# A routed expert layer: results weighted and added by the scatter itself, into two per-token sums

### Which function is being tuned?

```
w, eidx = top_k(masked_softmax(x @ gate), 4); w = w / sum(w)
out = sum over the 4 chosen experts e of  w[e] * (swiglu(x @ up[e]) @ down[e])
out = out + swiglu(x @ shared_up) @ shared_down
x = x + out
```

### What was edited?

A row of `xs` now carries the share in column `DIM + 1`; POOL writes it before each scatter of the attention stage, and for that `scatter(b, 0)` waits for `share_ready`. Column `DIM` holds the token's row, the same for its four choices, and is written once per four. `take` multiplies by the share. `store` adds into `x_sh` (even tiles, which already holds residual and shared result) or `yt` (odd tiles, one row per token, zeroed); it waits for the scatter two tiles before instead of its own. Four `y_sb` buffers take the place of three. The zero fill is one DMA of 2.2 MB and one of 128 KB. Layer 1 loads two rows per token and adds them with one TENSOR_TENSOR per block.

```diff
-NSTG_E, NXE, NDE, NYS = 4, 10, 4, 3
+NSTG_E, NXE, NDE, NYS = 4, 10, 4, 4
...
             done = TC * TOPK * b + n
-            pool.tensor_copy(xg[:, b % 2, c, DIM:DIM + 1].bitcast(mybir.dt.int32),
-                             ids[:, TC * b + c, k:k + 1]).then_inc(id_set, 1)
-            pool.wait_ge(id_set, done + 1)
+            if n == 0:
+                pool.wait_ge(share_ready, b + 1)
+            if k == 0:
+                pool.tensor_copy(xg[:, b % 2, c, DIM:DIM + 1].bitcast(mybir.dt.int32),
+                                 ids[:, TC * b + c:TC * b + c + 1]).then_inc(id_set, 1)
+            pool.tensor_copy(xg[:, b % 2, c, DIM + 1:DIM + 2], share[:, TC * b + c, k:k + 1]
+                             ).then_inc(id_set, 1)
+            pool.wait_ge(id_set, done + done // TOPK + 2)
...
-        for n in range(TOPK):
-            act.dma_start(yt[P + n * BATCH * SEQ:P + (n + 1) * BATCH * SEQ, :]
...
+        act.dma_start(yt.rearrange("(p r) d -> p r d", p=P),
+                      zero[:, 0:DIM].unsqueeze(1).broadcast_to([P, ROWS_X // P, DIM])
+                      ).then_inc(d_zero, 16)
+        act.dma_start(x_sh[0:P, :], zero[:, 0:DIM]).then_inc(d_zero, 16)
...
-                wait(dve, d_y, 16 * (r - NYS + 1))
-                nc.vector.tensor_copy(y_sb[:, r % NYS, :], p_y[:, 0:DIM]).then_inc(y_out, 1)
+                wait(dve, d_y[r % 2], 16 * ((r - NYS) // 2 + 1))
+                nc.vector.tensor_scalar(y_sb[:, r % NYS, :], p_y[:, 0:DIM],
+                                        xe[:, (NCH + r) % NXE, DIM + 1:DIM + 2], None, ALU.mult
+                                        ).then_inc(y_out, 1)
...
+            wait(pool, d_y[r % 2], 16 * (r // 2))
             pool.indirect_dma_start(
-                out=yt, out_offset=bass.IndirectOffsetOnAxis(ap=xe[:, (NCH + r) % NXE, DIM:DIM + 1].bitcast(mybir.dt.int32), axis=0),
-                in_=y_sb[:, r % NYS, :], in_offset=None).then_inc(d_y, 16)
-            pool.wait_ge(d_y, 16 * (r + 1))
+                out=(x_sh, yt)[r % 2],
+                out_offset=bass.IndirectOffsetOnAxis(
+                    ap=xe[:, (NCH + r) % NXE, DIM:DIM + 1].bitcast(mybir.dt.int32), axis=0),
+                in_=y_sb[:, r % NYS, :], in_offset=None, compute_op=ALU.add).then_inc(d_y[r % 2], 16)
...
         for n in range(2):
-            sp.wait_ge(E["d_sh"][n], 16 * (NCH // 2))
+            sp.wait_ge(E["d_y"][n], 16 * (NTILE // 2))
         x3_load(0)
         x3_load(1)
-        sp.wait_ge(E["d_y"], 16 * NTILE)
...
-        def comb(b, k):
+        def comb(b):
...
+            nc.vector.tensor_tensor(x3[:, b % NX3, :, :], x3[:, b % NX3, :, :], yg[:, b % 2, :, :], ALU.add
+                                    ).then_inc(S["x3_ready"], 1)
...
-                if u < 3 and blocks(t + 2):
-                    for k in ((0, 1), (2,), (3,))[u]:
-                        comb(t + 2, k)
+                if u == 2 and blocks(t + 2):
+                    comb(t + 2)
```

More of the change, by code:

```diff
@@ L131, in memory @@
                 ("rowid", [P, TC, NEXP]), ("rtop", [P, TC, 8]), ("same", [P, TC, TOPK, NEXP]),
-                ("slot", [P, NCH, TOPK], i32), ("share", [P, NCH, TOPK]), ("tab", [P, 2], i32), ("ids", [P, NCH, TOPK], i32), ("fill_i", [P, NEXP], i32),
+                ("slot", [P, NCH, TOPK], i32), ("share", [P, NCH, TOPK]), ("tab", [P, 2], i32), ("ids", [P, NCH], i32), ("fill_i", [P, NEXP], i32),
                 ("tab_f", [P, 82]), ("cnt_i", [P, NEXP], i32), ("jcol", [P, 1]))
@@ L159, in memory @@
                 ("ex", [P, 2, USUB, SEQ]), ("et", [P, 2, 4 * P]), ("k_st", [P, 2, 4, TC, SEQ]),
-                ("yg", [P, 2, TC, TOPK, DIM]), ("v_bd", [P, 2, TC, 2, H1, 32]),
+                ("yg", [P, 2, TC, DIM]), ("v_bd", [P, 2, TC, 2, H1, 32]),
                 ("osc", [P, TC, SUB * 16]), ("d", [P, TC, DIM]), ("sq", [P, TC * DIM]))
@@ L182, in attention_and_wkv @@
                       decay_h, gate_h, tri_h, base_h, jcol_h, ids_h, blank_h,
-                      x_mid, ctx_sum, ctx_total, xn_t, xs, yt):
+                      x_mid, ctx_sum, ctx_total, xn_t, xs, yt, x_sh):
     f32, f32r, bf16 = mybir.dt.float32, mybir.dt.float32r, mybir.dt.bfloat16
@@ L829, in scalar @@
         act.wait_ge(d_gate, 16 * 6)
-        for n in range(TOPK):
-            act.dma_start(yt[P + n * BATCH * SEQ:P + (n + 1) * BATCH * SEQ, :]
-                          .rearrange("(p r) d -> p r d", p=P),
-                          zero[:, 0:DIM].unsqueeze(1).broadcast_to([P, BATCH * SEQ // P, DIM])
-                          ).then_inc(d_zero, 16)
+        act.dma_start(yt.rearrange("(p r) d -> p r d", p=P),
+                      zero[:, 0:DIM].unsqueeze(1).broadcast_to([P, ROWS_X // P, DIM])
+                      ).then_inc(d_zero, 16)
+        act.dma_start(x_sh[0:P, :], zero[:, 0:DIM]).then_inc(d_zero, 16)
         body(1, False, False)
@@ L1308, in experts @@
     d_sh = [sem(f"d_sh{n}") for n in range(2)]
-    d_y = sem("d_y")
+    d_y = [sem(f"d_y{n}") for n in range(2)]
     d_pad = [sem(f"d_pad{n}") for n in range(2)]
@@ L1360, in rows @@
             wait(sp, et_split, q - NDE + 1)
-            wait(sp, d_y, 16 * (r - NXE + 1))
+            wait(sp, d_y[r % 2], 16 * ((r - NXE) // 2 + 1))
             if r < NEXP:
@@ L1382, in store_shared @@
             sp.wait_ge(sh_ready, ch + 1)
-            sp.dma_start(x_sh[ch * P:ch * P + P, :], x2e[:, ch % 2, :]).then_inc(d_sh[ch % 2], 16)
+            sp.dma_start(x_sh[P + ch * P:2 * P + ch * P, :], x2e[:, ch % 2, :]).then_inc(d_sh[ch % 2], 16)
         sp.wait_ge(A["wo_done"], 2 * NGRP * NBLK)
@@ L1669, in store @@
             if r == 0:
-                pool.wait_ge(A["d_zero"], 16 * (1 + TOPK))
+                pool.wait_ge(A["d_zero"], 16 * 3)
+                for n in range(2):
+                    pool.wait_ge(d_sh[n], 16 * (NCH // 2))
+            wait(pool, d_y[r % 2], 16 * (r // 2))
             pool.indirect_dma_start(
-                out=yt, out_offset=bass.IndirectOffsetOnAxis(ap=xe[:, (NCH + r) % NXE, DIM:DIM + 1].bitcast(mybir.dt.int32), axis=0),
-                in_=y_sb[:, r % NYS, :], in_offset=None).then_inc(d_y, 16)
-            pool.wait_ge(d_y, 16 * (r + 1))
+                out=(x_sh, yt)[r % 2],
+                out_offset=bass.IndirectOffsetOnAxis(
+                    ap=xe[:, (NCH + r) % NXE, DIM:DIM + 1].bitcast(mybir.dt.int32), axis=0),
+                in_=y_sb[:, r % NYS, :], in_offset=None, compute_op=ALU.add).then_inc(d_y[r % 2], 16)
         for r in range(NTILE):
@@ L1688, in layer1 @@
     ALU, ACT, AX = mybir.AluOpType, mybir.ActivationFunctionType, mybir.AxisListType
-    sh_blk = x_sh.rearrange("(i c p) d -> i p c d", c=TC, p=P)
+    sh_blk = x_sh[P:, :].rearrange("(i c p) d -> i p c d", c=TC, p=P)
     out_blk = out.rearrange("(i c p) d -> i p c d", c=TC, p=P)
-    yt_blk = yt[P:, :].rearrange("(i c p k) d -> i p c k d", c=TC, p=P, k=TOPK)
+    yt_blk = yt[P:, :].rearrange("(i c p) d -> i p c d", c=TC, p=P)
     sum_blk = summary.rearrange("(i c s) d -> i s c d", c=TC, s=2)
     (qk_w, v_w, wo_w, ffn_w, ident, ident16, mask1, rope_t, bd_mask, circ, gamma_r, beta_r, lam, lam_s,
-     neg_lam, rms_c, half1, sum_b, sum_t, sum_rows, wq_a, wq_b, wq_r, share) = (
+     neg_lam, rms_c, half1, sum_b, sum_t, sum_rows, wq_a, wq_b, wq_r) = (
         T[n] for n in """qk_w v_w wo_w ffn_w ident ident16 mask1 rope_t bd_mask circ gamma_r beta_r lam
-        lam_s neg_lam rms_c half1 sum_b sum_t sum_rows wq_a wq_b wq_r share""".split())
+        lam_s neg_lam rms_c half1 sum_b sum_t sum_rows wq_a wq_b wq_r""".split())
     sum_w, sum_cols = (T["sum_w0"], T["sum_w1"]), (T["sum_c0"], T["sum_c1"])
@@ L1787, in y_load @@
             wait(sp, S["x3_ready"], b - 1)
-            sp.dma_start(yg[:, b % 2, :, :, :], yt_blk[b]).then_inc(d_yg[b % 2], 16)
+            sp.dma_start(yg[:, b % 2, :, :], yt_blk[b]).then_inc(d_yg[b % 2], 16)
         def store(b):
@@ L2221, in norm_stats @@
                                     ).then_inc(VAR[n][0], 1)
-        def comb(b, k):
[L2224 to L2238, removed]
+        def comb(b):
+            dve.wait_ge(d_x3[b % 2], 16 * (b // 2 + 1))
+            dve.wait_ge(d_yg[b % 2], 16 * (b // 2 + 1))
+            nc.vector.tensor_tensor(x3[:, b % NX3, :, :], x3[:, b % NX3, :, :], yg[:, b % 2, :, :], ALU.add
+                                    ).then_inc(S["x3_ready"], 1)
         def norm1(b):
@@ L2367, in vector @@
         dve.wait_ge(A["s_set"], A_SET + 3)
-        for k in range(TOPK):
-            comb(0, k)
+        comb(0)
         norm1(0)
@@ L2462, in lay_out @@
     put("jcol", np.arange(P, dtype=np.float32).reshape(P, 1))
-    n = np.arange(BATCH * SEQ * TOPK, dtype=np.int32) + P
-    put("ids", n.reshape(NCH, P, TOPK).transpose(1, 0, 2))
+    put("ids", (np.arange(BATCH * SEQ, dtype=np.int32) + P).reshape(NCH, P).T)
     blank = np.zeros((P, XW), np.int32)
@@ L2509 @@
     x_mid = nc.dram_tensor("x_mid", (BATCH * SEQ, DIM), f32).ap()
-    x_sh = nc.dram_tensor("x_sh", (BATCH * SEQ, DIM), f32).ap()
```

(5 more changed lines are left out.)

### What did one profiled run look like?

The page is one execution under the profiler, slowest core; times in us unless marked ns, Lnnn a source line. Parts: engine busy times, 40 slices in busy tenths (PEclk is TensorE's granted clock), DMA queues, the critical chain, the costliest instruction groups (busy, mean ns, idle before and its releaser), DMA issues. The chain is left out here.

```text
span 1470.9 us, 25450 instructions
## 1 busy us (share of the span) xinstructions
PE 1150.6 (78%) x8276; PEld 970.3 (66%) x8338; DVE 954.6 (65%) x2322; ACT 564.7 (38%) x1990; POOL 489.1 (33%) x559
## 2 busy tenths in 40 slices
PE   6989898989898988557868777777378877788653
PEld 6879887878787878446757655665255655555431
DVE  5665777787877786786534344333277887878753
ACT  5424242424332423122423222222157765566541
POOL 1112122433343433333212222223233365544544
PEclk9999999999999999768979999999589998888875
DMA  5342001010101010335645322222410101000000
GB/s 176 103 140 105 30 8 37 24 45 24 45 24 37 31 37 20 99 116 160 183 127 171 85 75 75 75 78 82 149 37 30 38 15 51 16 8 15 8 22 22
DMA packets 70904, 96.48 MB, mean 66 GB/s; under 512 B 11752, under 2 KB 56264, under 8 KB 70648
## 3 DMA queue, kind: packets, MB, share of 16 engines
q1 hardware_dynamic: 55608, 67.05, 15.4%
q0 software_dynamic: 6912, 19.41, 3.4%
q10 hardware_dynamic: 8256, 8.39, 1.7%
HBM read 56.21 MB, written 38.61 MB: 64 GB/s over the span
## 5 line engine op out<-in xcount | busy, mean ns | idle before, releaser
L735 ACT ACTIVATE qk<-bank,b_col 128x256 f32<-128x256 f32 x256 | 107.2, 472 | 249.0 <-PE bank L511 230.9
L2085 ACT ACTIVATE ex<-bank,nmx 128x64 f32<-128x64 f32 x512 | 153.3, 335 | 94.9 <-DVE nmx L2280 86.2
L414 POOL TENSOR_TENSOR probs<-shifted,rowinv 64x512 f32<-64x512 f32 x64 | 71.0, 1109 | 275.0 <-DVE rowinv L907 206.1
L509 PE MATMUL bank<-xt_hi,w_hi 128*128 128x256 f32 x512 | 154.6, 302 | 8.8 <-DVE w_lo L871 4.9
L510 PE MATMUL bank<-xt_lo,w_hi 128*128 128x256 f32 x512 | 148.7, 290 | 0.0
L511 PE MATMUL bank<-xt_hi,w_lo 128*128 128x256 f32 x512 | 148.2, 290 | 0.0
L1671 POOL DMA_INDIRECT yt<-y_sb,xe x80 | 77.0, 962 | 211.5 <-DMA yt<-y_sb,xe 180.5
L1492 PE MATMUL bank<-down,act_t 88*128 x320 | 93.2, 416 | 49.4 <-DVE y_sb L1609 46.2
L1543 ACT ACTIVATE act_e<-bank 128x176 f32<-128x176 f32 x112 | 35.5, 317 | 241.4 <-PE bank L1438 241.2
L1851 POOL TENSOR_TENSOR k_bd<-k_st,bd_mask 128x512 f32<-128x512 f32 x64 | 69.2, 1082 | 175.6 <-PE bank L1966 141.2
L1609 DVE COPY y_sb<-bank 128x256 f32<-128x256 f32 x80 | 33.9, 424 | 131.9 <-DMA yt<-y_sb,xe 127.3
(11 more groups left out here) (296 smaller groups left out, 3224.1 us busy)
## 6 DMA issues: line engine op xcount, KB each, us to landing
xe<-xs SPq DMA_DIRECT2D x80, 136.0 KB, 2.4
yt<-zero ACTq DMA_DIRECT2D x4, 2048.0 KB, 16.1
yg<-yt SPq DMA_DIRECT2D x8, 1024.0 KB, 4.9
e_stage<-w_up SPq DMA_DIRECT2D x18, 352.0 KB
terms<-w_qkv SPq DMA_DIRECT2D x12, 512.0 KB, 4.9
down<-w_down SPq DMA_DIRECT2D x16, 176.0 KB
xs<-zero SPq DMA_DIRECT2D x17, 136.0 KB, 1.8
xin<-x SPq DMA_DIRECT2D x8, 256.0 KB, 3.0
```

Of the source, the lines that this page charges most:

```text
L414: pool.tensor_tensor(probs[r, :, SEQ * s:SEQ * s + SEQ], expd[r, :, :], rowinv[r, :].unsqueeze(2).broadcast_to([SEQ, TC * GH, SEQ]), ALU.m ...
L509: nc.tensor.matmul(out, l_hi, r_hi, start=start, stop=False, skip_group_check=True)
L735: ins = nc.scalar.activation(qk[:, par, hh, o, :], p_proj[hh % 2][:, o * TOK:o * TOK + TOK], ACT.Identity, bias=b_col[:, o, h:h + 1])
L2085: ins = nc.scalar.activation(ex[:, g % 2, j, :], p_s[g % 2][:, j * SEQ:j * SEQ + SEQ], ACT.Exp, bias=nmx[:, g % 2, j:j + 1], scale=SCALE1, ...
```

### How long did it take before?

| | us |
|---|---|
| median of 3 runs | 1482.86 (1481.78 to 1487.35) |
| profiled execution | 1472.69 |
| its span | 1470.9 |
| attention, to the last group | about 615 |
| shared expert and gate's tail | about 615 to 757 |
| routed tiles, first `y_sb` copy to last scatter landed | 756.85 to 1038.34 |
| layer 1 | 1038.34 to the end |

### Did it help?

The kernel now needs 3.8% less time.

The new kernel takes **1428.5 us** (median of 4, 1415.29 to 1429.47) against 1482.32 of the old one beside it. The ratio on record is 0.962, 95% interval 0.957 to 0.967 (the two medians alone give 0.964). The forecast was 1436. The profiled execution took 1428.95 us, its span 1427.1.

The account below looks back on a forecast made before the run. POOL's scatter was taken to bound the routed stage, with TensorE next. Terms -71.5 + 36.9 + 0.8 - 4.5 - 3.4 - 5 = -46.7 from 1472.69 gave 1426, plus a 10.2 offset 1436 us, range 1398 to 1496.

Parts of the forecast that it names:

- the period: Routed stage: time from scatter to scatter falls from 3.54 to 2.47 us with two in flight.
- L: Routed stage: one adding scatter's own time, 4.94 us, the plain 3.54 plus 1.4 for reading the target.
- my own rule: Routed stage: with two scatters in flight the period is the larger of 2.28 us and half of one scatter's time.
- The routed stage's sum: Routed stage: last scatter lands at 966.8 in place of 1038.34, -71.5 us.
- The share wait: Attention stage, six bodies: g_rstd 4.15 us late behind the scatters, 24.9 us, plus 12.0 of lost clock, together +36.9 us.
- Shared stage: Shared stage: four of the last 16 scatters gain a copy of 0.19 us, +0.8 us.
- Zero fill: ACT's queue: TensorE's stand for the qk copies goes, another of 2.5 us stays, -4.5 us, between -2 and -7.
- Layer 1: Head 8.65 to 5.25 us, -3.4; fewer DVE sums in six blocks, -5, between 0 and -11.
- The last step: Whole kernel: median of the runs lies 10.2 us above the profiled execution, as before, so 1426 becomes 1436 us.
- The read in series: Routed stage: target read wholly before the write, period 2.97, stage -36, total -11, 1472 us; chance 0.18.
- the adds one after another: Routed stage: one queue works adds off in turn, period 3.98, stage +33, total +58, 1541 us; chance 0.16.
- The hidden share wait: Attention stage: the wait for the share costs nothing after all, 1399 us; chance 0.09.

Follow-up runs that it names:

- the repeat: The new kernel itself, unchanged, measured once more on the same chip as two other versions: 1424.0 us, 0.963 of the old kernel.
- Experiments 1: New kernel with POOL's g_rstd moved ahead of the pair of scatters that waits for the share: 1387.1 us, 0.938 of the old kernel.
- Experiment 2: Old kernel with one added line, the first scatter of a block waits for the share: 1512.0 us, 1.024 of the old kernel.
- experiment 7: New kernel with its one zero fill of 2.2 MB issued as four DMAs of 512 KB: 1420.1 us in one run.
- experiment 6: New kernel with layer 1's one TENSOR_TENSOR per block put back to the old eight SCALAR_TENSOR_TENSOR: 1432.3 us in one run.
- Experiments 5: Scatters behind g_rstd, plus a third sum target, six y_sb buffers and a second TENSOR_TENSOR per block on DVE: 1394.6 us, 0.941 of the old kernel.
- 9: The kernel with three sums, with the third row of a token added on POOL in place of DVE: 1382.0 us, 0.935 of the old kernel.
- the eight executions: Eight profiled executions of kernels with the same two-row layer 1 code: 410.8 to 418.6 us from its first sum.

### Why was the prediction right, point by point?

**What bounds, and the period.** The bound and the number are right. Forecast were 2.47 us from copy 10 to copy 79; measured (995.48 - 825.94) / 69 = 2.457, and 2.38 in the repeat. L = 4.94 was forecast; with two in flight it is 4.9 in the median. But the step that made 4.94 was wrong: I added 1.4 us for a read that must be back before the write. Alone, the addition costs 0.85 us, mostly on POOL (1.56 for 0.96). By my own rule, the larger of 2.28 and half of L, 4.30 would have left the period at 2.28. The rest appears only with two in flight, which lengthen each other, and for that the prediction has no term. So the mechanism was half right, and that 1.4 came so close was luck. An adding scatter of 128 rows makes 144 packets where a plain one makes 48 ((14592 - 64 x 48) / 80), and the engines are held (0.081 x 1427.1 - 64 x 0.35) / 80 = 1.17 us each per scatter. The Trainium skill's rule for a DMA that adds (Collectives: The Full Stack, section The bandwidth ceiling) pointed the right way, but an estimate by its factor of two is 0.7 us, and the trace shows a factor of more than three; nor did the period stay at 2.28.

**The routed stage's sum.** -65.5 for -71.5. Copy 10 started 38.4 us after the first copy where I had 35.0, and the drain from the last copy to the last landing was 8.0 us where I had 4.6: I took an uncrowded scatter, but POOL was two tiles behind. Why copy 10 came later stays open. The multiply costs 0.48 for 0.42 and is hidden, as said.

**The share wait.** +34.5 for +36.9, with both terms mis-sized. The stands grew by 34.8 us, not 24.9: behind the share the pair takes 6.9 us, not 6.2, and more in the first and the last body (stands of 9.33 and 11.17 us). The clock cost about 4 us, not 12: TensorE's busy time in this stretch (before, then after; columns as in the earlier trace rows) grew by 4.1 us, and its other waits shrank by 4.4.

```profile
178.03:672.29 494.26, 417.44 (x3493) 387.59 (x3517) 375.05 (x886) 162.95 (x365) 166.06 (x218) 0.93 0.14 44
```

```profile
172.25:700.99 528.74, 421.56 (x3493) 391.40 (x3517) 374.49 (x886) 162.60 (x365) 167.44 (x231) 0.90 0.13 41
```

So the total is near because two errors cancel. I had read from one body that the clock stays at 1.00 after a stand of 3.1 us. In another body of the old kernel it did not, after 3.09 us at the same line (timeline, then the stretch):

```profile
325.45 0.66 PE L621 MATMUL bank<-ident,xg 128*128 128x128 f32 x4 [3.09 <-DVE xg L1057]
...
325.00:330.00 5.00, 4.55 (x27) 4.55 (x28) 3.91 (x12) 0.84 (x2) 0.70 (x1) 0.68 0.42 134
```

Over the 4.1 us behind each of the six stands that grew, the old kernel's granted clock was 0.60, 0.66, 1.00, 1.00, 0.58 and 0.50, the new one's 0.50, 0.61, 0.50, 0.59, 0.50 and 0.50 (0.50 is 1.2 GHz, 1.00 is 2.4). So most of that loss was in the old kernel already. Experiments 1 and 2 show cause and size from both sides.

**Shared stage.** +2.0 for +0.8. Experiment 2, without the extra copies, has 3.4 there, the others 0.8 to 4.9; so the copies are not what decides, and what does stays open.

**Zero fill.** -5.8 at body 2 for -4.5. The stand for `qk` is gone, the 2.5 us stand before it stayed, as said; experiment 7 confirms that the smaller fill does it.

**Layer 1.** The head is 5.7 us for a forecast 5.25. Its reason was in part wrong: load to first sum stayed 5.0 us (experiment 6), and the gain is the shorter sums alone. The rest gained 6.0 for 5 in this pair, but by the median of the eight executions it gained 11 us (413.5 less the first sum's 0.7, against 423.9): the sums called free were not, and the true size lies at the upper end of the range given, 0 to 11. Experiments 5, 6 and 9 show that what DVE has to add paces layer 1.

**The sum.** 1426 was forecast on the scale of the profiled execution, 1428.95 measured; of -46.7 us -43.8 came, with the routed stage 6.0 us short of its forecast and the other terms together 3.1 us better than theirs. The last step failed: I added 10.2 us because the old kernel's profiled execution lay that far under its median. The new one's lies on its median.

**Rivals.** The read in series (period 2.97) and the adds one after another (3.98) are out: 2.46 with two in flight, 4.30 with one. The hidden share wait is out by experiment 2.

### What carries over to other kernels?

A wait put into an in-order queue is priced by what stands behind it, not by itself: here one line cost 36 us, and moving two scatters behind the instruction that TensorE needed got nearly all of it back. When one stage's work is handed to a DMA, look at how many are in flight and how evenly they start, and count the small operation that it leaves in a later stage by that stage's pace: a sum of 0.69 us on DVE in each of eight blocks, 5.5 us in all, was 13 us of time; 1.26 us each on an idle POOL cost 1 to 2 us in the head and none behind it. And a forecast that lands on the number can still have its mechanism wrong: only the run with one scatter in flight showed where the period came from.

### What did the runs show of the hardware?

- An adding scatter of 128 rows of 1 KB: 1.56 us on POOL for 0.96, 144 packets for 48, engines held 1.17 us for 0.35, and yet, alone, no later landing behind POOL's instruction (2.5 to 2.65 us for 2.58).
- Adding scatters landed 3.9 us after issue when alone, 4.2 in bunched pairs, and 3.8 at an even 2.28 us with three allowed in flight; row loads beside them took 2.1, 3.1 and 2.3 us. Evenly spaced scatters were less crowded than pairs.
- The granted clock after a stand of TensorE of 3.1 us was 1.00 in one body and 0.68 over the 5 us around and behind the stand's end in another.
